# The last stage of a four-block kernel: turning, copying, splitting and normalising its tokens earlier in the order of work

**Profile.** One profiled execution on the slowest core, in us unless ns is written; L12 is line 12 of the kernel. 1 busy time (PEld: TensorE's weight loads), 2 busy tenths in 40 slices (PEclk: granted clock), 3 DMA queues, 4 the chain that ended last, 5 costly groups with the idle time before them and its releaser, 6 DMA issues. The chain is left out here.

```text
span 1830.4 us, 37160 instructions
## 1 busy us (share of the span) xinstructions
PE 1507.4 (82%) x14066; PEld 786.8 (43%) x14138; DVE 1341.5 (73%) x2672; ACT 820.7 (45%) x1278; POOL 449.4 (25%) x469
## 2 busy tenths in 40 slices
PE   5769999999999579999999755887787856799993
PEld 3522222222222136666676644222222223577993
DVE  6736778776887678888888566999999956554432
ACT  2466666666666244444444263000001057656541
POOL 2340000000000015555555620000000122243565
PEclk9989999999999889999999966999999977899996
DMA  8543433343343470000000056322222000455795
GB/s 287 230 163 86 120 101 109 104 122 106 105 111 86 133 277 1 2 2 2 2 2 2 4 196 231 109 84 84 94 84 83 13 13 11 137 182 169 248 300 161
DMA packets 130164, 199.35 MB, mean 109 GB/s; under 512 B 35824, under 2 KB 83760, under 8 KB 128464
## 3 DMA queue, kind: packets, MB, share of 16 engines
q1 hardware_dynamic: 106928, 179.02, 29.8%
q10 hardware_dynamic: 18976, 9.70, 1.8%
q0 software_dynamic: 4096, 8.40, 1.6%
HBM read 109.50 MB, written 57.41 MB: 91 GB/s over the span
## 5 line engine op out<-in xcount | busy, mean ns | idle before, releaser
L655 ACT ACTIVATE arena<-ps 128x1024 f32<-128x1024 f32 x256 | 248.3, 1022 | 187.7 <-PE ps L582 187.7
L1236 DVE SCALAR_TENSOR_TENSOR arena<-arena,masks 128x1024 f32<-128x1024 f32 x256 | 320.4, 1321 | 6.2 <-PEq L1189 5.3
L1206 PE MATMUL ps<-arena 128*32 128x512 f32 x2048 | 244.7, 623 | 70.9 <-DVE arena L1236 70.9
L674 DVE TENSOR_SCALAR arena<-arena 128x1024 f32<-128x1024 f32 x256 | 170.4, 676 | 93.2 <-ACT arena L655 92.2
L1497 ACT ACTIVATE arena<-ps 128x512 f16<-128x512 f32 x256 | 152.2, 595 | 172.1 <-PE ps L1427 170.4
L1463 PEld LDWEIGHTS ps<-arena 128*128 128x128 f16 x3072 | 191.1, 98 | 60.0 <-DVE arena L1602 5.0
L1427 PE MATMUL ps<-arena 128*128 128x512 f16 x768 | 208.4, 382 | 6.4 <-DVE arena L1602 6.2
L1602 DVE SCALAR_TENSOR_TENSOR arena<-ps,arena 128x512 f16<-128x512 f32 x256 | 172.5, 685 | 55.4 <-ACT arena L1497 54.6
L1463 PE MATMUL ps<-arena 128*128 128x128 f16 x3072 | 210.9, 219 | 1.4 <-DVE arena L1602 0.7
L1715 POOL TENSOR_TENSOR arena<-arena 128x512 f32<-128x512 f32 (+2 forms) x192 | 157.2, 819 | 158.4 <-DVE arena L1661 147.7
L1206 PEld LDWEIGHTS ps<-arena 128*32 128x32 f32 x2048 | 62.5, 114 | 246.9 <-issue 127.2
(11 more groups left out here) (229 smaller groups left out, 2164.9 us busy)
## 6 DMA issues: line engine op xcount, KB each, us to landing
arena<-rec_rows SPq DMA_DIRECT2D x256, 128.0 KB, 2.7
arena<-arena SPq DMA_DIRECT2D x92, 320.0 KB
arena<-gat_rows SPq DMA_DIRECT2D x8, 2048.0 KB, 7.7
qk_parts<-arena SPq DMA_DIRECT2D x8, 1024.0 KB, 4.4
arena<-qk_parts SPq DMA_DIRECT2D x32, 256.0 KB, 2.8
gat_values<-arena SPq DMA_DIRECT2D x16, 512.0 KB, 2.7
arena<-gat_values SPq DMA_DIRECT2D x16, 512.0 KB, 8.5
sorted_x<-arena SPq DMA_DIRECT2D x12, 512.0 KB
```

The lines of the kernel that those rows point to most:

```text
L655: nc.scalar.activation(weights(c, n), k.bank2(BANKS[2 * (n % 2)]), ACT.Exp, scale=SCALE).then_inc(exp_done, 1)
L674: nc.vector.tensor_scalar(p, p, E_LO, E_HI, ALU.max, ALU.min).then_inc(clip_done, 1)
L1206: last = nc.tensor.matmul(k.ps[h * HS:(h + 1) * HS, 4 * u + bank + half, :], w[:, u, c * P + h * HS:c * P + (h + 1) * HS], halves(pm[:, 4 ...
L1236: nc.vector.scalar_tensor_tensor(out=pm[:, 4 * (c % 2) + h, :], in0=rows[:, u, h, :], scalar=small[:, u, c * H + h:c * H + h + 1], in1=edg ...
```

**Old kernel.**

| what | before |
|---|---|
| median of three runs | 1829.26 us |
| the profiled execution, its time / its span | 1832.44 us / 1830.4 us |
| busy in the span: PE, DVE, ACT, POOL | 82%, 73%, 45%, 25% |
| dense pass begins (first L2001) | 1490.0 us |
| first segment's scatters (L1945) in the chain that ended last | begin 1545.79 to 1564.47 us |
| last segment's scatters, part in that chain | begin 1734.87 to 1745.12 us |
| chain from 1490 to 1800 us, by share | L2058 22.3%, L2048 16.8%, issue 8.7%, L1945 7.9%, L2001 7.6% |

**Computes.**

```python
def _L1_ffn_ref(x, W1, b1, Wg, bg, Wd, bd):
    xf = x.reshape(-1, orig_shape[-1])
    H = jax.nn.gelu(xf @ W1 + b1, approximate=False)          # 128 -> 512
    probs = jax.nn.softmax((H @ Wg + bg) / TEMP, axis=-1)      # 512 -> 8
    assign = jnp.argmax(probs, axis=-1)
    out = jnp.zeros_like(xf)
    for e in range(Wd.shape[0]):
        y = H @ Wd[e] + bd[e]                                  # 512 -> 128
        sel = (assign == e)[:, None]
        out = out + jnp.where(sel, probs[:, e:e + 1] * y, 0.0)
    return out.reshape(orig_shape)
...
    x = x + _L1_ffn_ref(_layernorm(x, axis=-1), ...)
```

**Patch.** In the PE stream `turn(m + 1)` moves from behind `hidden(m, 2)` to behind `hidden(m, 1)`, ahead of the logits of that quarter. In the ACT stream `x_high(m + 1)` moves from quarter 3 to quarter 2 of unit m and stands ahead of `normalise`, which comes two quarters sooner. In the DVE stream `x_low(m + 1)` moves from quarter 3 to quarter 2, directly ahead of `h_low`, and `offsets` comes two quarters sooner. No instruction is added or taken away.

```diff
@@ PE
                 if m < UNITS:
                     hidden(m, j)
+                if j == 1 and m + 1 < UNITS:
+                    turn(m + 1)
                 if j == 1 and 1 <= m <= UNITS and (m - 1) % SEG_UNITS:
                     logits(m - 1)
                 if quarter == 5 or j == 0 and m >= 6 and (m - 2) % SEG_UNITS == 0 and m - 2 < UNITS:
                     logits(m - 1 if quarter == 5 else m - 2)
-                if j == 2 and m + 1 < UNITS:
-                    turn(m + 1)
                 if j == 3 and m % 2 == 0 and 1 <= m // 2 <= BATCHES:
                     rank(m // 2 - 1)
@@ ACT
                 if 1 <= quarter <= K * UNITS:
                     gelu(quarter - 1)
-                g, part = divmod(quarter + 4, 8)
+                if j == 2 and m + 1 < UNITS:
+                    x_high(m + 1)
+                g, part = divmod(quarter + 6, 8)
                 if 1 <= g < BATCHES and part < 4:
                     normalise(g, part)
-                if j == 3 and m + 1 < UNITS:
-                    x_high(m + 1)
@@ DVE
+                if j == 2 and m + 1 < UNITS:
+                    x_low(m + 1)
                 if 1 <= quarter <= K * UNITS:
                     h_low(quarter - 1)
...
                 if g < BATCHES:
                     if part < 2:
                         statistics(g, part)
+                        if part == 1:
+                            offsets(g - 1)
                     elif part == 2:
                         variance(g)
-                    elif part == 3:
-                        offsets(g - 1)
-                elif g == BATCHES and part == 3:
+                elif g == BATCHES and part == 1:
                     offsets(g - 1)
-                if j == 3 and m + 1 < UNITS:
-                    x_low(m + 1)
                 if j == 2 and m % 2 == 0 and 1 <= m // 2 <= BATCHES:
                     gate(m // 2 - 1)
```

**Predicted.** From 1490 us on, TensorE's stream and what it waits for were taken to set the time. 1829.3 us less 3 (mixed stage), less 3 (before the scatter), plus 1 (delayed gate) gave about 1824.5 us, range 1818 to 1831 us.

**Outcome.** New time over old: 1.0048, so close to no change.

| | median | runs | lowest to highest |
|---|---|---|---|
| before | 1829.60 us | 6 | 1828.68 to 1831.48 us |
| after | 1838.99 us | 6 | 1835.67 to 1841.06 us |

The ratio is 1.0048 with a 95% interval of 1.0035 to 1.0061: the change made the kernel slower, by 9.4 us between the medians. In the traces the stage that the change touches is about 3 us longer, and that is far steadier.

A forecast was written before the change was run, and what follows sets the result against it.

The forecast's parts named there:

- I expect most of these waits to vanish: At each unit's first quarter, TensorE's waits for the new tokens' low part, 17.9 us in ten, would mostly go.
- the mixed stage can return perhaps 3 us: Between 1600 and 1680 us, where TensorE idles 8.0 us for all reasons, the change would save perhaps 3 us.
- the rest of the waits lies before the scatter; I give it 3 us: Before the scatter, where ACT and DVE are hardly faster than TensorE at its lower clock, 3 us saved.
- one wait there, 4.54 us: TensorE's wait at 1550 us, while GpSimd scatters the first segment: shortening it gives nothing, leaving 13.4 us.
- one split and a part of the transposes: At the gate whose wait leads to the scatter, 0.69 us of split plus some transposes ahead cost about 1 us.
- The forecast's own way to the other side: Eight gates delayed by split and transposes, removed waits becoming gelu waits: near 1833 us; slower by over 0.2% given 0.10.

**Why the prediction was wrong.**

The forecast was 1824.5 us with a range of 1818 to 1831 us; the median came to 1838.99 us, beyond the range and on the other side.

**The main cause.** The split of the next unit's tokens was moved to the head of VectorE's work in the quarter that also holds the gate (in some units the variance too), and there it first waits for ScalarE's copy: 6.5 us in seven waits from 1568 to 1710 us, where VectorE waited 2.2 us in four. The gates of quarters 34, 42, 50 and 58 end 1.1 us later, and with them the low part of the next sorted tile and the rank, for which TensorE waits. While dense and sorted pass run together, TensorE idles for 17.1 us instead of 11.6 us. Its waits there, before and then after:

```profile
PE ps L2040 <- DVE arena L2319: 6.7, 5, 1.9
...
PE ps L2016 <- DVE place_i L2315: 2.8, 2, 1.4
PE ps L2026 <- DVE arena L2266: 1.1, 1, 1.1
PE ps L2001 <- DVE arena L2230: 0.6, 2, 0.3
```

```profile
PE ps L2040 <- DVE arena L2319: 11.1, 6, 3.5
...
PE ps L2026 <- DVE arena L2266: 4.2, 2, 2.7
PE ps L2016 <- DVE place_i L2315: 1.3, 2, 0.7
```

The wait for the sorted tile's low part (L2319) grew by 4.4 us and that of the rank for the gate (L2266) by 3.1 us. With the split alone put back, TensorE's idle time in the stretch is 12.2 us, at the same busy time (115.0 and 115.1 us), and the whole stage is 340.4 us, as before. That kernel took 1832.53 us beside 1833.53 us for the kernel before.

**The step "I expect most of these waits to vanish" was right.** TensorE's wait for the split fell from 17.9 to 1.7 us.

**The step "the mixed stage can return perhaps 3 us" was wrong.** It took an upper bound, 8.0 us of idle time of TensorE for all reasons, for a share of this reason. Of the 17.9 us, the rows above have only 0.6 us in the stretch in which both passes run. The wait that mattered there was for the sorted tile's low part, 6.7 us, on the engine that the change holds up at that moment. The stretch grew by 3.0 us, from 128.1 us (two traces) to 131.1 us (mean of four).

**The step "the rest of the waits lies before the scatter; I give it 3 us" was wrong.** Before the first scatter nothing was gained: TensorE idles there for 18.5 us before and 18.3 us after. The waits for the split fell from 8.7 to 1.7 us, but waits for gelu, for the gate and for the second attention grew by 6.3 us. The gain came behind the start of the scatters: quarter 32 begins 75.3 to 75.6 us behind the first dense quarter (four traces) instead of 77.8 to 78.1 us (two), and the wait for the sorted rows in front of quarter 33 took it back, 5.5 us instead of 3.1 us. The forecast had put one wait there, 4.54 us, at nothing; two more of 1.15 and 2.92 us lay there too.

**The step "one split and a part of the transposes cost about 1 us" was the mis-sized term.** It charged one gate, that of quarter 18, ahead of the first scatter; that one is 0.5 us later. Where sorted tiles stand around the gate it is 1.1 us later each time, and TensorE idles 5.3 us longer (16.9 us, mean of four traces, against 11.6 us). Both passes grow by less, 3.0 us, since TensorE was also busy for 2.3 us less, at a higher granted clock in three of the four traces (0.95 to 0.96 against 0.93).

**What delays the first scatter is not the split.** It begins 55.9 to 56.5 us behind the first dense quarter instead of 55.5 to 55.8 us. With transposes, copy and split sooner, but normalise as it was, it begins at 55.5 us, as before; with normalise alone sooner, at 57.4 us. There and in the full change the normalise stands in ScalarE's stream ahead of the exponentials of the gate, which begin 48.4 us behind the first dense quarter before, 49.2 us in the full change and 50.0 us with normalise alone. The step of the gate at whose end they begin in the kernel before (L2256) ends at 48.4 to 48.6 us in all three, so it is ScalarE that is late. Behind them in that stream comes a gelu, behind that gelu `h_low`, and behind `h_low` on VectorE the route.

**The forecast's own way to the other side** was a split ahead of every gate and removed waits that turn into waits for gelu, near 1833 us. Both parts are seen: the gates, and the waits for gelu, 0.8 us that became 8.2 us, all ahead of the sorted pass. It did not name the sorted tile's low part, where most of the loss is.

**The other moves.** With normalise and transposes sooner, and copy and split at their old places, TensorE idles for 11.7 us in the stretch, with normalise alone for 10.1 us: the transposes cost little beside the split. With transposes, copy and split sooner but normalise as it was, it idles for 18.4 us, and the kernel took 1839.36 us beside 1833.53 us, a ratio of 1.0038 (1.0013 to 1.0063). Each of these is one trace.

**What stays open.** The stage that the change touches is 3.0 us longer (343.3 us, mean of four traces, against 340.3 us, mean of two). The first comparison showed 9.4 us. The other 6.4 us are not explained. In the traces the code ahead of the first dense quarter, the same in all kernels, takes longer or shorter too: that quarter began at 1493.0 to 1494.4 us in four traces of the full change, at 1485.2 and 1490.0 us in two of the kernel before, and anywhere from 1488.1 to 1493.5 us in five of the variants. A second comparison of the same pair gave 3.1 us, ratio 1.0014 (0.9990 to 1.0039). Chance could explain that, but four late starts out of four are odd, and no run settled whether something about the full kernel makes its earlier stages late.

**What to carry to other kernels.**

Before moving an instruction sooner in a queue, list what stands behind it in the same turn of the loop, and who waits for the last of that; the 16.2 us that TensorE no longer waited for the split came back as its waits for gelu, gate, sorted tile and sorted rows. Take the wait that is to go from the window in which its removal would shorten something, not from the whole stage: of 17.9 us over all, 0.6 us lay where both passes run, and the rest stood ahead of a sorted pass that the change did not let start sooner. When the end-to-end time scatters by more than the effect, compare the touched stage from its own first instruction: it repeated within 1.5 us where the times of one kernel ranged over 20 us. And compare the idle time of the engine that sets the pace, not only the length of a stretch: the length moved with the granted clock too.

**What the runs showed of the hardware.**

A GpSimd product of 128x1024 values that takes 2.3 to 2.6 us in most batches took 8.9 to 10.7 us in some, in code that no kernel here changes. In every one of the eleven traces there is one at the last batch but one (9.44 us in the first trace of before), and in two of the traces of the full change a second one, at different batches; the batch with it lasted 45.2 or 45.4 us instead of 42.8 us. The operations of VectorE beside it (L1236, 128x1024, two inputs) show who pays. Where the product took 2.4 to 2.6 us, one of them took 3.40 us instead of 1.27 us. Where it took 9.44 or 10.70 us, six or seven of them ran one behind the other at 1.27 us each, and the product ended 2.2 us after the last of them. The Trainium skill, page "SBUF — State Buffer", section "SBUF: two separate sides", says that some operations of VectorE, such as those with two inputs from SBUF, and those of GpSimd share a pair of ports under an exclusive lock, held for a whole instruction. The traces agree: in each of these batches one of the two was held up by about the time of the other. No run shows why VectorE gave way in most batches and not in these.

Between quarters 33 and 63 TensorE was busy for 113.4 to 119.0 us with the same instructions, at a granted clock of 0.96 to 0.92. Busy time at 1.2 GHz counted by half, it is 107.4 to 108.6 us in all eleven traces. The four traces of the unaltered full change alone differ by 1.7 us in busy time, at 0.93 to 0.96.

The kernel before, unchanged, took 1825.79 to 1845.55 us in 31 runs on one chip and 1830.08 to 1850.11 us in 13 runs on another, while its six runs of the first comparison stood within 2.8 us. The interval from six runs of each kernel, 1.0035 to 1.0061, excluded zero by far, and yet the second comparison and the touched stage show about 3 us, not 9.4 us.
